# Second attention's odd batches by one subtraction and one exp, expert ranks of two batches side by side, norms as tensor_scalar, in a four-layer kernel

## The diff under test

- Scores: batch 1 of each half now goes as batch 3 does. DVE subtracts the minimum from all 512 columns into `at_exp`, and ACT takes one exp over them, in place of eight exps with a bias.
- Ranks: two matmuls with the identity put the two batches of a tile on partitions 0 to 15 and 32 to 47, so one `max` and one `match_replace` per round serve both; the count runs over 64 columns, and the second batch's 16 is added by `skip` in the product that gives the places. The last part is a step of its own (23).
- Norms: `apply` is a `tensor_scalar` with two scalars per partition in place of a `scalar_tensor_tensor` with a broadcast operand; statistics of norms 3 and 4 are steps of their own (24 of `ec`, 18 of `ao`), and the top 2 of the mixture is cut in steps 6, 7 and 8.
- ORDER is written anew for all four engines. Of it the diff shows the lines from the second tile half of the expert choice to the start of the mixture.

```diff
--- before.py
+++ after.py
@@ -63,10 +63,11 @@
         self.bank = [stack.enter_context(nc.psum_tensor(f"bank{i}", [P, 512], F32)) for i in range(8)]
         self.resid = self.sb("resid", [P, NT, D])
         self.mhalf = self.sb("minus_half", [P, NB])
-        self.ones = self.sb("ones", [HT * E0, P])
+        self.ones = self.sb("ones", [48, S])
+        self.skip = self.sb("slots_of_first_batch", [48, 1])
         self.zero = self.sb("zero", [P, 512], BF16)
         self.scratch = self.sb("tables", [P, 8])
-        self.in_resid, self.s_ones = self.sem("in_resid"), self.sem("s_ones")
+        self.in_resid, self.s_ones, self.s_skip = self.sem("in_resid"), self.sem("s_ones"), self.sem("s_skip")
 
     def sb(self, name, shape, dt=F32, stack=None):
         return (stack or self.stack).enter_context(self.nc.sbuf_tensor(name, shape, dt))
@@ -172,9 +173,8 @@
     def apply(self, dve):
         dve.wait_ge(*self.s_rs.at(1))
         for k in range(HT):
-            dve.scalar_tensor_tensor(self.z[:, k, :], self.x(k), self.mv[:, k, 0:1],
-                                     self.rstd[:, k:k + 1].to_broadcast((P, D)), ALU.subtract, ALU.mult
-                                     ).then_inc(self.s_z.sem, 1)
+            dve.tensor_scalar(self.z[:, k, :], self.x(k), self.mv[:, k, 0:1], self.rstd[:, k:k + 1], ALU.subtract,
+                              ALU.mult).then_inc(self.s_z.sem, 1)
 
 
 class Perceiver:
@@ -529,6 +529,9 @@
                 rows = slice(kind * S, (kind + 1) * S)
                 dve.memset(self.var[rows, 0:1], mul).then_inc(self.s_var, 1)
                 dve.memset(self.var[rows, 1:2], add).then_inc(self.s_var, 1)
+        if k == 23:
+            dve.memset(G.skip[0:32, :], 0.0).then_inc(G.s_skip, 1)
+            dve.memset(G.skip[32:48, :], float(K0)).then_inc(G.s_skip, 1)
         if k in (1, 2):
             self.stats(dve, k - 1)
         if k in (3, 4):
@@ -829,9 +832,9 @@
         self.zT = sb("zT", [P, HT, P])
         self.mx, self.tot, self.rtot = (sb(n, [P, HT]) for n in ("max", "sum", "rsum"))
         self.probs = sb("probs", [P, HT, E0])
-        self.best = [sb(f"best{i}", [R, 2, 8]) for i in range(2)]
-        self.left = [sb(f"left{i}", [R, 2, S]) for i in range(2)]
-        self.taken, self.count, self.place = (sb(n, [R, P]) for n in ("taken", "count", "place"))
+        self.best = [sb(f"best{i}", [48, 8]) for i in range(2)]
+        self.left = [sb(f"left{i}", [48, S]) for i in range(2)]
+        self.taken, self.count, self.place = (sb(n, [48, S]) for n in ("taken", "count", "place"))
         self.oh = sb("one_hot", [P, HT, E0, SLOTS])
         self.ohg = sb("one_hot_gated", [P, HT, E0, SLOTS])
         self.ohT = sb("one_hot_gated_T", [P, HT, 2, P])
@@ -842,7 +845,7 @@
         self.s_lg = sem("s_lg")
         self.s_sm = sem("s_sm", 5)
         self.s_e = sem("s_e")
-        self.s_pt, self.s_v = sem("s_pt"), sem("s_v", 11)
+        self.s_pt, self.s_v = sem("s_pt"), sem("s_v", 7)
         self.s_pl = sem("s_pl")
         self.s_oh, self.s_ohg = sem("s_oh", HT), sem("s_ohg")
         self.s_g = sem("s_g", HT)
@@ -872,11 +875,18 @@
             mm.then_inc(self.s_lg.sem, 1)
         if k == 8:
             pe.wait_ge(*self.s_sm.at(5))
-            pe.transpose(self.small[0:self.R, self.PT:self.PT + P], self.probs[:].rearrange("p t e -> p (t e)"), ident
-                         ).then_inc(self.s_pt.sem, 1)
+            for b in range(2):
+                rows = slice(b * S, (b + 1) * S)
+                mm = pe.matmul(self.small[32 * b:32 * b + self.R, self.PT:self.PT + S],
+                               self.probs[rows].rearrange("p t e -> p (t e)"), ident[rows, rows], start=True, stop=True)
+            mm.then_inc(self.s_pt.sem, 1)
         if k == 10:
-            pe.wait_ge(*self.s_v.at(11))
-            pe.transpose(self.small[:, self.PL:self.PL + self.R], self.place[:], ident[0:self.R, 0:self.R]).then_inc(self.s_pl.sem, 1)
+            pe.wait_ge(*self.s_v.at(7))
+            for b in range(2):
+                rows = slice(32 * b, 32 * b + self.R)
+                mm = pe.matmul(self.small[b * S:(b + 1) * S, self.PL:self.PL + self.R], self.place[rows],
+                               ident[rows, rows], start=True, stop=True)
+            mm.then_inc(self.s_pl.sem, 1)
         if k == 12:
             if self.before:
                 pe.wait_ge(*self.before.s_x.at(1))
@@ -982,24 +992,23 @@
         if k == 9:
 
             dve.wait_ge(*self.s_pt.at(1))
-            src = self.small[0:R, self.PT:self.PT + P].rearrange("p (b s) -> p b s", b=2)
+            src = self.small[0:48, self.PT:self.PT + S]
             for r in range(K0 // 8):
-                for b in range(2):
-                    dve.max(self.best[r][:, b, :], src[:, b, :]).then_inc(self.s_v.sem, 1)
-                dve.wait_ge(*self.s_v.at(4 * r + 2))
-                for b in range(2):
-                    dve.match_replace(self.left[r][:, b, :], self.best[r][:, b, :], src[:, b, :], -1.0
-                                      ).then_inc(self.s_v.sem, 1)
-                dve.wait_ge(*self.s_v.at(4 * r + 4))
-                src = self.left[r]
-            dve.tensor_scalar(self.taken[:], self.left[1][:].rearrange("p b s -> p (b s)"), -1.0, None, ALU.is_equal
-                              ).then_inc(self.s_v.sem, 1)
+                dve.max(self.best[r][:], src).then_inc(self.s_v.sem, 1)
+                dve.wait_ge(*self.s_v.at(2 * r + 1))
+                dve.match_replace(self.left[r][:], self.best[r][:], src, -1.0).then_inc(self.s_v.sem, 1)
+                dve.wait_ge(*self.s_v.at(2 * r + 2))
+                src = self.left[r][:]
+        if k == 23:
+            dve.tensor_scalar(self.taken[:], self.left[1][:], -1.0, None, ALU.is_equal).then_inc(self.s_v.sem, 1)
             dve.wait_ge(G.s_ones, 1)
-            dve.wait_ge(*self.s_v.at(9))
+            dve.wait_ge(G.s_skip, 2)
+            dve.wait_ge(*self.s_v.at(5))
 
             dve.tensor_tensor_scan(self.count[:], G.ones[:], self.taken[:], 0.0, ALU.mult, ALU.add).then_inc(self.s_v.sem, 1)
-            dve.wait_ge(*self.s_v.at(10))
-            dve.tensor_tensor(self.place[:], self.count[:], self.taken[:], ALU.mult).then_inc(self.s_v.sem, 1)
+            dve.wait_ge(*self.s_v.at(6))
+            dve.scalar_tensor_tensor(self.place[:], self.count[:], G.skip[:, 0:1], self.taken[:], ALU.add, ALU.mult
+                                     ).then_inc(self.s_v.sem, 1)
         if k == 11:
             G.wait(dve, "iota")
             dve.wait_ge(*self.s_pl.at(1))
@@ -1019,6 +1028,7 @@
             dve.wait_ge(*self.s_sc.at(1))
             dve.tensor_tensor(part, bank[3][:, 0:HT * D].rearrange("p (t d) -> p t d", t=HT), part, ALU.add
                               ).then_inc(self.s_x.sem, 1)
+        if k == 24:
             for t in range(HT):
                 self.norm3.stats(dve, t, self.s_x.at(1))
             for t in range(HT):
@@ -1064,7 +1074,7 @@
         self.s_zt, self.s_ztc = sem("s_zt"), sem("s_ztc")
         self.s_q, self.s_qx = sem("s_q"), sem("s_qx", 2)
         self.s_s, self.s_mn = sem("s_s", HB), sem("s_mn", HB)
-        self.s_sub = sem("s_sub")
+        self.s_sub = sem("s_sub", HB // 2)
         self.s_e = sem("s_e", HB)
         self.s_sum = sem("s_sum", HB // 2)
         self.s_rz, self.s_rx = sem("s_rz", HB), sem("s_rx", HB)
@@ -1119,21 +1129,20 @@
         b = self.batch(k, 2 + half)
         if b is not None:
             i = b % 2
-            if half == 0:
-                if b < HB - 1:
-                    act.wait_ge(*self.s_mn.at(b + 1))
-                if 2 <= b < HB - 1:
+            if half == 0 and not i:
+                act.wait_ge(*self.s_mn.at(b + 1))
+                if b >= 2:
                     act.wait_ge(*self.s_t.at(b - 1))
                     act.wait_ge(*self.s_rz.at(b - 1))
-            if b == HB - 1:
+            if i:
                 if half == 0:
-                    act.wait_ge(*self.s_sub.at(1))
+                    act.wait_ge(*self.s_sub.at(b // 2 + 1))
                     act.activation(self.ex[i][:], self.ex[i][:], ACT.Exp, scale=-1.0).then_inc(self.s_e.sem, 1)
                 return
             for j in range(half * NJ, half * NJ + NJ):
                 e = act.activation(self.ex[i][:, j, :], bank[i][:, j * S:(j + 1) * S], ACT.Exp,
                                    bias=self.nmax[i][:, j:j + 1], scale=-1.0,
-                                   accum_out=None if i else self.zsum[i][:, j:j + 1])
+                                   accum_out=self.zsum[i][:, j:j + 1])
             if half:
                 e.then_inc(self.s_e.sem, 1)
 
@@ -1146,10 +1155,11 @@
             dve.tensor_reduce(self.nmax[b % 2][:], self.banks[b % 2][:].rearrange("p (j s) -> p j s", j=2 * NJ), AX,
                               ALU.min).then_inc(self.s_mn.sem, 1)
         b = self.batch(k, 2)
-        if b == HB - 1:
+        if b is not None and b % 2:
             dve.wait_ge(*self.s_mn.at(b + 1))
```

(32 more changed lines are left out.)

## The program it belongs to

```python
x = x + perceiver_attention(ctx, layernorm(x))     # 16 heads of 64
z = layernorm(x)                                   # expert choice
probs = softmax(z @ choice_w.T)                    # 8 experts
G, I = top_k(probs.T, 16)                          # every expert takes 16 of the 64 tokens of a batch
x = x.at[I].add(G * (silu(z[I] @ w1) @ w2))
q, k, v = heads(layernorm(x) @ wq + bq), heads(ctx @ wk + bk), heads(ctx @ wv + bv)   # 16 heads of 8
attn = softmax(q @ k.T / sqrt(8) + (1 - mask) * -1e9) * group_prob
x = x + (attn @ v) @ wo + bo                       # masked attention, "the second attention"
z = layernorm(x)                                   # token choice: 2 of 16 experts, and one shared
x = x + (silu(z @ Sg) * (z @ Su)) @ Sd + sum_e cw[e] * (silu(z @ Wg[e]) * (z @ Wu[e])) @ Wd[e]
```

## Where the time went without the edit

| | before |
|---|---|
| measured, median of 3 | 161.75 us (161.4 to 162.16) |
| profiled execution, its own time | 163.17 us |
| span of its slowest core (core 5) | 160.6 us |
| PE busy, 0 to 20 / 20 to 75 / 75 to 88 us | 20.00 / 54.06 / 13.00 us |
| PE busy, 88 to 97 / 97 to 108 / 108 to 124 us | 7.12 / 10.62 / 13.85 us |
| PE busy, 124 to 135 / 135 to 148 / 148 to 161 us | 10.40 / 12.76 / 9.88 us |
| ACT busy, 97 to 108 us | 10.04 us |
| granted TensorE clock, every core | 1.000 |
| chain that ended last: PE, DVE, ACT, issue | 66%, 10%, 8%, 7% |
| chain: ranks of `ec1`, `ec_best` to `ec_place` | 93.24 to 96.42 us |
| DMA share, 88 to 97 us (late weights) | 0.86 |
| POOL, one weight piece: cast L1323, remainder L1325, mean | 538 ns, 1035 ns |

### One profiled run, no edit

The page is one execution under the profiler, slowest core; times in us unless marked ns, Lnnn a source line. Parts: engine busy times, 40 slices in busy tenths (PEclk is TensorE's granted clock), DMA queues, the critical chain, the costliest instruction groups (busy, mean ns, idle before and its releaser), DMA issues.

```text
span 160.6 us, 4660 instructions; the slowest of 8 cores (158.1 to 160.6 us)
## 1 busy us (share of the span) xinstructions
PE 147.5 (92%) x1446; PEld 117.5 (73%) x1446; DVE 103.8 (65%) x318; ACT 87.4 (54%) x317; POOL 49.7 (31%) x73
## 2 busy tenths in 40 slices
PE   5869899999999999999999789999896899999993
PEld 1238799999979898868997434774463578998992
DVE  1266899775826547787125884189769887857582
ACT  3015546769449683865492126993581973167320
POOL 1020313555225227555601770305428041100000
PEclk9999999999999999999999999999999999999999
DMA  3999995000000000000005970000000000000001
GB/s 68 167 291 377 278 321 210 4 4 0 4 0 0 6 2 6 0 0 4 0 4 191 221 163 5 4 0 0 4 2 0 0 4 2 2 0 4 0 0 65
DMA packets 3814, 9.69 MB, mean 60 GB/s; under 512 B 720, under 2 KB 1360, under 8 KB 3536
## 3 DMA queue, kind: packets, MB, share of 16 engines
q1 hardware_dynamic: 3792, 9.41, 20.8%
HBM read 9.15 MB, written 0.26 MB: 59 GB/s over the span
## 4 chain that ended last, share of the span: by engine, by line
PE 66%; DVE 10%; ACT 8%; issue 7%; DMA 4%; POOL 1%; DVEq 1%; ACTq 0%; POOLq 0%
PE bank L401 9%; PE bank L1372 8%; PE bank L335 6%; PE bank L346 6%; ACT at_exp L1134 5%; PE bank L1441 5%; PE bank L429 5%; PE bank L444 5%; PE bank L415 4%; DMA kv<-in_kv 4%; PE bank L1220 2%; PE bank L809 2%; DVE norm_z L175 2%; PE bank L1491 1%; PE bank L1234 1%
## 5 line engine op out<-in xcount | busy, mean ns | idle before, releaser
L646 POOL TENSOR_TENSOR pc_probs<-pc_exp,pc_exp_rsum 128x512 f32<-128x512 f32 x16 | 16.6, 1040 | 29.0 <-PE bank L415 17.9
L487 ACT ACTIVATE pc_exp<-bank,pc_neg_max 128x128 f32<-128x128 f32 x64 | 22.7, 376 | 5.3 <-DVE pc_neg_max L602 4.1
L401 PE MATMUL bank<-pc_kvT,pc_q 128*128 128x128 f32 x128 | 17.1, 278 | 0.5 <-DVE pc_q L522 0.5
L401 PEld LDWEIGHTS bank<-pc_kvT,pc_q 128*128 128x128 f32 x128 | 15.7, 191 | 1.0 <-issue 0.7
L522 DVE COPY pc_v<-bank 128x512 f32<-128x512 f32 x16 | 11.0, 685 | 6.9 <-PE bank L346 6.9
L498 ACT ACTIVATE pc_probsT<-bank 128x512 f32<-128x512 f32 x16 | 9.6, 603 | 10.3 <-PE bank L415 10.3
L1134 ACT ACTIVATE at_exp<-bank,at_neg_max 128x64 f32<-128x64 f32 x48 | 13.2, 332 | 3.3 <-DVE at_neg_max L1146 3.3
L487 ACT ACTIVATION_READ_ACCUMULATOR pc_exp<-bank,pc_neg_max 128x1 f32 x64 | 13.8, 216 | 0.0
L1382 ACT ACTIVATE mg_silu<-bank 128x256 f32<-128x256 f32 x18 | 6.8, 385 | 11.7 <-PE bank L1372 6.6
L602 DVE TENSOR_REDUCE pc_neg_max<-bank 128x4 f32<-128x512 f32 x16 | 11.0, 688 | 3.2 <-PE bank L401 3.1
L170 POOL TENSOR_TENSOR norm_rstd<-norm_vareps,minus_half 128x2 f32<-128x2 f32 x6 | 4.2, 705 | 23.7 <-DVE norm_vareps L166 23.7
(11 more groups left out here) (188 smaller groups left out, 383.8 us busy)
## 6 DMA issues: line engine op xcount, KB each, us to landing
w<-in_w SPq DMA_DIRECT2D x2, 1024.0 KB, 13.5
wqk<-in_wqk SPq DMA_DIRECT2D x4, 384.0 KB, 9.3
wg<-in_wg SPq DMA_DIRECT2D x1, 576.0 KB, 5.0
wu<-in_wu SPq DMA_DIRECT2D x1, 576.0 KB, 9.0
wd<-in_wd SPq DMA_DIRECT2D x1, 576.0 KB, 10.9
kv<-in_kv SPq DMA_DIRECT2D x2, 256.0 KB, 8.3
wv<-in_wv SPq DMA_DIRECT2D x1, 512.0 KB, 11.1
wout<-in_wout SPq DMA_DIRECT2D x1, 512.0 KB, 10.4
```

The lines of the kernel that those rows point to most:

```text
L401: mm = pe.matmul(bank[c % 2][:, k * P:(k + 1) * P], self.q[:, b, h:h + 2, :], self.kvT[:, b, :], start=True, stop=True)
L487: e = act.activation(self.ex[i][:, k, :], bank[i][:, k * P:(k + 1) * P], ACT.Exp, bias=self.nmax[i][:, k:k + 1], scale=-1.0, accum_out=sel ...
L646: pool.tensor_tensor(self.pn[n % 2][:], self.ex[n % 2][:], self.rz[n % 2][:].unsqueeze(2).to_broadcast((P, 4, P)), ALU.mult).then_inc(self ...
```

## A guess before measuring

TensorE was taken as busy up to 88 us, then waiting until 124 us for short VectorE and ScalarE chains. Gains of 4.9 us less 1.2 left 3.7 us, giving 158.0 us, range 155.9 to 160.6.

## On the chip

Run time went up by 0.68%.

| | before | changed |
|---|---|---|
| measured beside each other, median of 4 | 161.77 us (161.4 to 162.16) | 163.12 us (162.93 to 163.48) |
| ratio | | 1.0068, 95% interval 1.0039 to 1.0096 |
| spans of the cores, profiled execution | 158.1 to 160.6 us | 156.2 to 160.8 us |
| granted clock, mean of a core | 1.000 on all | 0.931 to 0.934 on six |
| measured again later, another call | 162.55 us | 159.41 us, ratio 0.9836 (0.9786 to 0.9887) |

The account below looks back on a forecast made before the run.

Parts of the forecast that it names:

- an earlier start of the mixture ends the kernel as much earlier: Behind 88 to 124 us the mixture fills TensorE again, so starting it earlier ends the kernel about as much earlier.
- Shorter ranks of the expert choice: Second half's chain, 93.24 to 96.42 us: two rounds save about 0.9 us, work over 64 columns some 0.3, together 1.2.
- The product that ends the second expert choice: At 107.17 us, behind transposes waiting for batch 1's exps; the new list puts it ahead of them, counted as 1.5 us.
- Fewer exps in the second half, and norm 4 no longer behind batch 1's sum: Second half's exps from 118.82 us shortened, first half's norm 4 no longer behind batch 1's sum: another 1.2 us.
- the costs that the forecast had set against its gains: VectorE subtractions, four GpSimd weight splits ahead of the second half's norm 3, and PE work refilling gaps: 1.2 us off.
- Norms, 1.0 us: One application from 502 to an estimated 250 ns; half a microsecond per pair, about two pairs on the chain: 1.0 us.
- The sum: Gains of 1.2 + 1.5 + 1.2 + 1.0 = 4.9 us, less 1.2 us of costs, leaving 3.7 us.
- The way in which it could end slower: GpSimd's weight splits hold norm 3's inverse root and batch 1's spread sums; mixture loses, 162.3 us; slower overall had 0.05.

## Afterwards

### Why the prediction was wrong

The main cause of the measured 163.12 us is TensorE's clock. In the first measurement six of the eight cores were granted 0.81 from about 103 us to the end, some 57 us, and spanned 159.8 to 160.8 us, while in the same execution the core that kept 1.00 spanned 156.2 us. The same kernel with nothing edited, run again in a later call with all cores at full clock, spanned 155.6 to 156.0 us and took 159.41 us, 0.9836 of before. So the fall of the clock cost about 4 us (160.3 us, the median of the six cores, less 156.2). The kernel before took 161.77 us beside it, and kept 1.000 on all cores of its profiled execution.

Point by point:

- That an earlier start of the mixture ends the kernel as much earlier. This step failed. The starts below are medians of the cores, counted from the last residual sum of the perceiver attention, read from each trace.

| start or end, us | before | changed, 0.81 | changed, 1.00 |
|---|---|---|---|
| residual sum of the second expert choice | 25.1 | 23.6 | 23.4 |
| first gate and up product | 43.8 | 42.1 | 40.4 |
| end of the kernel | 77.3 | 78.5 | 74.1 |

  At full clock the step holds: 3.4 us earlier at the first gate and up product, 3.2 us at the end. At 0.81 the 1.7 us that were left became a loss of 1.2. The forecast had taken for granted that TensorE keeps the clock that the page of before shows, and named no way in which it could fail.
- Shorter ranks of the expert choice, 1.2 us. From the first `ec_best` to the end of `ec_place` it took 3.18 us before (93.24 to 96.42) and 2.40 us after (92.05 to 94.45): 0.8 us. The direction was right, the forecast half as large again as measured. It had counted a dropped operation at its whole length, 208 ns for a MAX8, but two of them one behind the other take 0.36 us on the chain and one takes 0.23:

```profile
93.24 0.36 DVE ec_best L988 x2
...
93.69 0.49 DVE ec_left L991 x3
```

```profile
92.05 0.23 DVE ec_best L997
...
92.38 0.29 DVE ec_left L999 x2
```

- The product that ends the second expert choice, no longer behind batch 1's exps, 1.5 us. From the end of the ranks to that product it was 10.71 us before and 9.87 us in the changed kernel at full clock (medians of the cores): 0.84 us. With the ranks that makes the 1.7 us of the table. It hangs on TensorE's order: with that order alone put back in the changed kernel it was 11.99 us.
- Fewer exps in the second half, and norm 4 no longer behind batch 1's sum, 1.2 us. From the residual sum of the second expert choice to the first gate and up product the table has 18.7 us before and 17.0 at full clock, 1.7 us less, norms and the costs that the forecast had set against its gains included. With GpSimd's splits alone put back in the changed kernel it was 17.9 us, so about half of this came from where GpSimd does its splits.
- Norms, 1.0 us from an estimate of 250 ns against 502. No run shows the 250 ns: the operation gave next to nothing. The median of one application between 60 and 135 us is 352 ns before (331 at the least) and 343 after (320). The mean of 502 ns had waits in it: under GpSimd's work a pair takes 1.40 us, with GpSimd quiet 0.60 us. What was won here, up to 0.8 us for a pair, was won by the list, which has GpSimd quiet when a norm is applied after 80 us. The Trainium skill, page SBUF — State Buffer, section Who interferes with whom, says that a VectorE operation with two SBUF inputs and a GpSimd operation that reads SBUF contend, as does a tensor_scalar in a two-port mode, and that the one which comes first holds the shared ports for its whole instruction. The trace agrees as far as the wait goes: 1.39 us for the form with two inputs and 1.40 for the tensor_scalar, against 0.60; in which mode the tensor_scalar ran no run shows.
- The sum. Full clock gave 3.2 us of the forecast 3.7, and 159.41 us lies within the range of 155.9 to 160.6 us; the measured 163.12 us doesn't. That the sum comes near at full clock is in part luck, as it was put down to the wrong parts: ranks, product and norm operation were each counted too large, and what the new GpSimd list brings by keeping VectorE free was counted only as a cost. The new operations with the old lists took 165.14 us, 1.0185 of before. With GpSimd's splits alone put back to their old places the ratio to before was 0.9938 (0.9894 to 0.9983) in ten executions and 1.0020 (0.9968 to 1.0072) in four, with TensorE's order around the expert products alone put back 1.0003 and 1.0051, against 0.9836 and 0.9774 of the changed kernel. So with the old lists the operations cost time, and most of the gain hangs on these two places of the lists.
- The way in which it could end slower, that GpSimd's splits hold norm 3 and the second half starts no sooner, at 162.3 us. The time was near by luck, the mechanism wasn't it: the second expert choice ended 1.5 us sooner, and norm 3 wasn't held. Laid over the kernel before, the splits cost nothing (ratio 1.0000).

What brings 0.81 stays open. The kernel before didn't have it in its profiled execution, and none of nine later ones had it in theirs, the changed kernel twice among them. The mean clock of 0.93 that six cores had in each execution of the first measurement came in none of the 61 executions of those nine; two cores had 0.83 in one of them, the new operations with the old lists, which took 178.76 us and was not profiled. Ahead of the fall TensorE is busy almost without a gap from 97 us on (10.94 of 11 us), with 128 expert products back to back, and GpSimd is busy for 7.90 of 11 us against 1.59 before. That each or both of these are the trigger is a guess: they ran just the same, at 1.00, in the later runs. The Trainium skill, page TensorE: Matmul & The Clock Gate, section Seeing it yourself, tells of a peak-current limit that takes a whole die to 13/16, 0.81, once three of its cores run dense matmuls. The level agrees with the 0.81 here. Its reach differs: here each execution left one pair of cores at 1.00 and took both other cores of that die, and the measurement decides. Nor is the condition enough here: in the later run at 159.41 us all eight cores ran the same dense products at 0.997 or over.

### What to carry to other kernels

Before you count filled gaps of TensorE as time, name the clock as a way to lose them. Here 0.81 over the last 57 us cost some 4 us, whatever brought it, and the cores that escaped showed in the same execution what the change was worth. Look at the spans and clocks of all cores first, and measure on more than one occasion when they differ. A mean duration that comes with a wide spread holds waits: look at the least and the median before a cheaper operation is credited with it, and see what GpSimd does at that moment.

### What the runs showed of the hardware

- A third level of the clock, 0.81, came on six cores between 102.7 and 103.5 us and stayed to the end, with one pair of cores free of it in each of four executions. A product of 128 columns took 310 ns in the mean at it and 277 ns at full clock.
- The 1.2 GHz level came back from a gap: with TensorE busy for 0.14 of 2 us (104 to 106 us) the next 2 us were granted 0.55, and the eight products that followed took 2.05 us for 1.13 at full clock. The kernel was the changed one with TensorE's order around the expert products put back.
- VectorE's comparison `ec_taken`, a tensor_scalar on 48 x 64, took 186 ns in the changed kernel and, with the old lists, 714 ns while GpSimd split a weight and 484 ns while it worked on the mask.
